# Windowed attention layers on eight cores: the projection ahead of the scores, the cosine product ahead of the maxima

## The diff under test

TensorE's slot begins with the projection of q and k of the new unit and has the scores of the older one behind it. VectorE's slot has the cosine product of the new unit ahead of the maxima and their subtraction of the older one. No operation is added or removed.

```diff
@@ VectorE's slot
                     centre(f)
+                if new is not None:
+                    rotate(new, 0)
                 if soft is not None:
                     soften(soft)
-                if new is not None:
-                    rotate(new, 0)
@@ TensorE's slot
                 n, fills = v_steps(s)
+                if new is not None:
+                    project_qk(new)
                 if soft is not None:
                     score(soft)
-                if new is not None:
-                    project_qk(new)
```

## The computation

```python
q, k, v = split(shift_tokens(x) @ Wqkv[i])          # 16 heads of 64
q, k = l2norm(q) * q_scale, l2norm(k) * k_scale
q = q * cos * scale + rotate_half(q) * sin * scale
k = k * cos / scale + rotate_half(k) * sin / scale
sim = where(mask, -max, q @ k2.T * 8)               # window of 32: own block and the one before
x = (softmax(sim) @ v2) @ Wo[i] + x
x = ffn_layer(shift_tokens(x)) + x
```

## The kernel as it stood

| what | before |
| --- | --- |
| median of 3 executions (lowest, highest) | 970.96 us (959.14 to 972.44) |
| the profiled execution, its span on the slowest core | 962.08 us, 960.5 us |
| TensorE, VectorE, ScalarE, GpSimd busy, share of the span | 87%, 69%, 66%, 40% |
| chain that ended last: TensorE, ScalarE, VectorE, GpSimd | 49%, 7%, 6%, 2% |
| granted TensorE clock of the slowest core, mean | 0.949 |

### Profiler output for the unedited kernel

How to read it: one execution, slowest core, us unless ns; L and a number is a source line. 1 busy time by engine, 2 the same in 40 slices (tenths; PEclk the granted TensorE clock), 3 DMA queues, 4 the chain that set the end, 5 groups by cost and what they waited for, 6 DMA issues and landing times.

```text
span 960.5 us, 24704 instructions; the slowest of 8 cores (947.5 to 960.5 us)
## 1 busy us (share of the span) xinstructions
PE 835.9 (87%) x7532; PEld 502.2 (52%) x7532; DVE 663.0 (69%) x993; ACT 637.7 (66%) x1279; POOL 379.6 (40%) x326
## 2 busy tenths in 40 slices
PE   2286988978699999999999999999999999999984
PEld 1111332322366666666666666666666666666662
DVE  4395666730577888777887768878777878777752
ACT  0302655556667787878777886878878688687842
POOL 9101221312344654445534545345453455434330
PEclk9655999989799999999999999999999999999997
DMA  3353002200244444335333344334443353333310
GB/s 88 86 60 82 2 12 61 66 3 15 88 143 122 122 141 128 90 108 156 114 113 94 114 146 119 113 94 128 134 132 94 100 156 103 98 97 94 103 43 14
DMA packets 71606, 90.59 MB, mean 94 GB/s; under 512 B 12696, under 2 KB 54440, under 8 KB 71224
## 3 DMA queue, kind: packets, MB, share of 16 engines
q1 hardware_dynamic: 71480, 89.02, 32.7%
HBM read 24.35 MB, written 1.71 MB: 27 GB/s over the span
## 4 chain that ended last, share of the span: by engine, by line
PE 49%; issue 7%; ACT 7%; DVE 6%; DMA 2%; POOL 2%; SPq 1%; DVEq 0%; ACTq 0%; POOLq 0%
PE pscore L1117 7%; PE pqk L1094 7%; PE pqk L1170 5%; PE pout L1152 5%; PE pqk L1102 5%; PE pturn L1170 4%; PE pturn L1136 4%; PE py L1162 3%; PE pscore L1111 2%; POOL prob L776 2%; ACT sq L972 1%; DMA rinv<-rinvc 1%; DVE qkn L838 1%; DVE xa L887 1%; SPq L714 1%
## 5 line engine op out<-in xcount | busy, mean ns | idle before, releaser
L776 POOL TENSOR_TENSOR prob<-prob,rec 128x480 f32<-128x480 f32 x96 | 116.4, 1212 | 316.8 <-DVE rec L856 316.8
L772 POOL TENSOR_TENSOR rot<-rot,swp 128x640 f32<-128x640 f32 x96 | 150.7, 1569 | 57.8 <-DVE swp L829 57.8
L426 ACT ACTIVATE a_work<-a_pS 128x640 f32<-128x640 f32 x128 | 88.4, 704 | 109.8 <-PE a_pS L478 107.9
L829 DVE TENSOR_TENSOR rot<-raw,table 128x640 f32<-128x640 f32 x96 | 96.1, 1001 | 62.8 <-ACT raw L973 62.8
L829 DVE TENSOR_TENSOR swp<-swp,table 128x640 f32<-128x640 f32 x96 | 98.6, 1027 | 39.3 <-DMA swp<-raw 38.6
L373 DVE TENSOR_REDUCE a_halfmax<-a_pG 128x1 f32<-128x512 f32 x120 | 79.5, 688 | 42.3 <-PE a_pG L459 40.7
L968 ACT ACTIVATE raw<-pqk,scales 128x320 f32<-128x320 f32 x96 | 50.5, 526 | 86.4 <-PE pqk L1094 86.1
L307 POOL TENSOR_TENSOR a_diag<-a_work,a_misc 128x128 f32<-128x128 f32 x80 | 36.5, 456 | 164.4 <-ACT a_work L426 161.0
L1117 PE MATMUL pscore<-qkn 64*64 64x96 f32 x1920 | 100.9, 249 | 0.0
L1117 PEld LDWEIGHTS pscore<-qkn 64*64 64x64 f32 x1920 | 82.7, 134 | 22.7 <-issue 22.7
L838 DVE SCALAR_TENSOR_TENSOR qkn<-rinv,rot 128x640 f32<-128x640 f32 x96 | 86.0, 896 | 6.8 <-DMA rinv<-rinvc 5.9
(11 more groups left out here) (153 smaller groups left out, 1717.9 us busy)
## 6 DMA issues: line engine op xcount, KB each, us to landing
swp<-raw SPq DMA_DIRECT2D x192, 160.0 KB, 2.1
rinv<-rinvc SPq DMA_DIRECT2D x384, 80.0 KB, 2.1
raw_w<-in_w_qk SPq DMA_DIRECT2D x24, 256.0 KB, 2.9
raw_w<-in_w_v SPq DMA_DIRECT2D x12, 256.0 KB, 3.3
wo<-in_w_oB SPq DMA_DIRECT2D x24, 128.0 KB, 2.3
w<-in_w SPq DMA_DIRECT2D x6, 384.0 KB, 3.4
table<-in_cB SPq DMA_DIRECT2D x1, 1280.0 KB, 7.0
a_kstack<-part_scr SPq DMA_DIRECT2D x6, 192.0 KB
```

Source lines behind the costliest of these rows:

```text
L426: nc.scalar.activation(prob[:, n % NPROB, :].rearrange("p (c n) -> p c n", c=C), chunks((pS0, pS1)[n % 2]), ACT.Exp, scale=SCALE_A).then_i ...
L772: nc.gpsimd.tensor_tensor(rot[:, u % 2, :, :], rot[:, u % 2, :, :], swp[:, u % 2, :, :], ALU.add).then_inc(rotated, 1)
L776: nc.gpsimd.tensor_tensor(prob[:, u % 2, :, :], prob[:, u % 2, :, :], rec[:, u % 2, :].rearrange("p (b o) -> p b o", o=1).broadcast_to([P, ...
L829: nc.vector.tensor_tensor(dst[:, u % 2, :, :], src[:, u % 2, :, :], table[:, which:4:2, cols], ALU.mult).then_inc(done, 1)
```

## On the chip

Slower: a run takes 9.1% more time than it did.

| what | before | after |
| --- | --- | --- |
| median (lowest, highest), 4 executions each | 970.57 us (959.14 to 972.44) | 1055.77 us (1054.45 to 1058.14) |
| ratio after to before, 95% interval | | 1.0905 (1.0847 to 1.0962) |
| span of the profiled execution, slowest core | 960.5 us | 1053.4 us |
| TensorE, VectorE, ScalarE, GpSimd busy, share of the span | 87, 69, 66, 40% | 81, 65, 60, 38% |
| chain that ended last: TensorE, ScalarE, VectorE, GpSimd | 49, 7, 6, 2% | 24, 15, 12, 1% |

A forecast was written before the change was run, and what follows sets the result against it. The prediction took ScalarE's loop to become the bound: 175 us of new idle time less 135 us replaced gives 40 us more, with TensorE's saving lost, for 1008 us, range 975 to 1040 us.

The forecast's parts named there:

- The sum, 40 us: ScalarE's loop in the layers: 175 us of new idle time less 135 us of old, 40 us more.
- The score's wait: TensorE's 14.4 us wait for normalised q and k; projection ahead of the score was to remove 10 to 14 us.
- the other side: ScalarE's queue has slack, TensorE stays the bound and loses most waits: about 948 us; faster by over 2% given 0.09.
- The new idle time: ScalarE idle before the exponentials, behind product, maximum and subtraction: some 1.9 us a slot, 175 us in 92 slots.
- the prediction's slot: One slot of the trace before: last q copy ends 606.02, product 607.01; exponentials could start at about 608.55.
- The old idle time: ScalarE's waits before, 82.0 us for projection, 13.4 for transposes, some 135 with smaller ones; nearly all to be replaced.
- TensorE's next projection waits for the logarithm: TensorE runs ahead no further, as the logarithm stands behind the exponentials; its 10 to 14 us saving is lost.

## Afterwards

### Why the prediction had the direction and missed the size

The prediction said 1008 us, with a range of 975 to 1040; the kernel took 1055.77 us, against 970.57 before. Direction and mechanism held: ScalarE's loop became the bound. The sum, 40 us, was less than half of what it had to be. (970.96 and 40 make 1011; the 3 us down to 1008 are not worked out.)

**The main cause, shown.** The cosine product waits for the new unit's copies of q and k. Placed ahead of the maxima, it makes each slot one serial loop: ScalarE's copies, product, maximum, subtraction, exponentials, logarithm and the rest of ScalarE's queue up to the next copies. (TensorE's next projection, behind the logarithm, held up those copies only 12 times, 14.3 us in all.) A slot grew from 7.09 to 7.97 us; 0.88 us in 96 slots is 85 us. With VectorE's half of the change alone the time was 1087.21 us (ratio 1.119); with TensorE's half alone 970.61 (0.998); with the product of a unit one slot older in the same place, so that nothing there waits for this slot's copies, 967.65 (0.993), though that product was nearly as long, 1.16 us on average against 1.22. The wait is not the whole price either: with the wait ahead of the maxima and the product behind them the kernel took 998.06 us (1.029). Nor do GpSimd's additions, which stretch the product, make the loss: with VectorE's half alone only 17 of 96 products ran beside one and the mean of all 96 was 1.07 us, against 1.00 before, and that kernel was the slowest of these.

**The score's wait, counted as 10 to 14 us saved.** The wait went, but nothing was gained even without the loop. With TensorE's half alone the score waited 3.6 us instead of 14.4, and the projection, now at the slot's head, waited 13.7 us for VectorE's split of the next chunk's stream. The 948 us given for the other side rested on TensorE losing its waits; with its half alone it lost the largest, and the time was 970.61.

**The new idle time, 1.9 us a slot and 175 us in all.** This was too small. ScalarE waited 140.5 us for the subtraction and, just ahead of it in the same stretch, 57.0 us for the transposes, 197.5 us together. From the end of the last copy to the start of the exponentials the prediction's slot gave 2.53 us; after the change it was 2.98 on average, and about 0.4 of the 0.45 us more are the product's length. The product was taken at 0.82 us from one slot of the trace before, in which GpSimd's addition ended 0.11 us after the product's start and cost it nothing. The mean before was already 1.00 us. After the change it was 1.22: 29 products ran beside no instruction of GpSimd and took 0.82 or 0.83 us each, 57 ran beside its addition of the rotated halves and took 1.36 on average (20 of them beside a second instruction of GpSimd as well), and 10 ran beside its subtraction for the next weights alone and took 1.54. In 56 of the 57 the addition had begun first, and VectorE waited for it. One such pair in the timeline after:

```profile
656.03 1.53 POOL L772 TENSOR_TENSOR rot<-rot,swp 128x640 f32<-128x640 f32 x1
656.69 1.55 DVE L829 TENSOR_TENSOR rot<-raw,table 128x640 f32<-128x640 f32 x1 [1.47 <-ACT raw L973]
```

The addition ends at 657.56 and the product at 658.24, 0.68 us later; in all 56 pairs where the addition had begun first the product ended 0.68 to 0.71 us behind it. It goes the other way round as well: with ScalarE's logarithm ahead of the exponentials, 32 additions began during a product, each ended 1.40 to 1.41 us behind it, and they took 2.0 to 2.1 us instead of 1.53. The Trainium skill states on the page "SBUF — State Buffer", section "SBUF: two separate sides", that a VectorE instruction with two SBUF inputs and a GpSimd instruction that reads SBUF take a shared port pair as an exclusive lock for a whole instruction. The constant distances, 0.68 to 0.71 and 1.40 to 1.41 us behind whichever began first, agree with a lock and not with shared bandwidth. 0.40 us a slot in 96 slots is 38 us, an upper bound on what that reading missed: the idle time came out 197.5 - 175 = 22.5 us larger.

**The old idle time, of which the new one was to replace nearly all 135 us.** This is the step that failed. After the change ScalarE still stood idle for 231.2 - 197.5 = 34 us in other waits: 14.3 us for projections (12 times, about once per chunk), 8.7 us for the feed-forward's centring, and small ones. The wait for the transposes, 13.4 us before and among those to be replaced, even grew to 57.0. So the sum was not 175 - 135 = 40 but 231.2 - 141.5 = 90 us, and with slots of equal count 88 us. Of the 50 us missing, 34 are the waits that stayed and 22.5 the new idle time taken too small; 6.5 go the other way, as the old idle time was 141.5 and not 135.

**TensorE's next projection waits for the logarithm, and its saving is lost there.** The wait came, 38.3 us in 39 slots, but there was no saving to lose: TensorE's half alone, with 1.3 us of this wait, gave none. Something came with it that the prediction did not see: behind some of these waits, and of those for VectorE's split of the next stream, TensorE's granted clock fell, in the layers from 1.00 to 0.97 on average. The slot behind one of them, in columns of window, length, busy times of TensorE, its weight loads, VectorE, ScalarE and GpSimd, granted clock, DMA share and GB/s:

```profile
652.00:654.00 2.00, 0.15 (x7) 0.04 (x1) 1.85 (x3) 1.18 (x3) 0.00 (x0) 1.00 0.37 142
...
655.00:656.00 1.00, 1.00 (x12) 0.79 (x13) 0.22 (x1) 1.00 (x4) 1.00 (x1) 0.73 0.00 1
656.00:657.00 1.00, 1.00 (x15) 0.78 (x11) 0.31 (x1) 0.52 (x2) 1.00 (x2) 0.50 0.64 151
657.00:658.00 1.00, 1.00 (x7) 0.96 (x6) 1.00 (x1) 0.00 (x0) 0.56 (x1) 0.50 0.46 113
...
659.00:660.00 1.00, 1.00 (x6) 0.40 (x6) 1.00 (x2) 0.21 (x1) 0.00 (x0) 1.00 0.43 166
```

TensorE stood almost idle from 652 to 654; some 2 us later its clock was at 0.50, the lower of its two levels (1.2 of 2.4 GHz), and the score's 20 matmuls took 1.75 us instead of 1.04. Over the whole span TensorE was busy 852.5 us instead of 835.9 for the same matmuls. Taken as they stand, these busy times put at most 16.6 us on the lower clock; no run took it away by itself.

**What stays open.** How the loss splits between wait, product and GpSimd's lock: the wait alone cost 26 us, and with half the product ahead 19 us came back, but no run kept the new unit's product ahead and removed GpSimd's addition from beside it. A reordering of ScalarE (logarithm, copy of the values and inversion ahead of the exponentials) gave 1065.61 us: the transposes then waited 63.6 us for the division, and a slot took 8.08 us. Why the changed order on TensorE, harmless alone, takes some 30 us off VectorE's half (1087.21 to 1055.77) is told only by waits: the copies waited 59.1 us for the projection with the score ahead and 14.3 with the projection ahead.

### What to carry to other kernels

Before an operation is moved earlier in an in-order queue, follow its wait through every queue behind it until it comes back to itself: if it does so within one step of the pipeline, the sum of that loop can become the new period, as it did here. Work can stand early if what it reads is a step old; the same product in the same place, of the unit before, cost nothing. When idle time is netted against idle time, count only waits that the new one truly covers, and take an operation's length from its mean with the neighbours it will have, not from one slot.

### What the runs showed of the hardware

- GpSimd's 128x640 f32 addition, begun first, kept its 1.53 us (55 of 56 times) when VectorE's product of two f32 SBUF operands fell on it, and the product ended 0.68 to 0.71 us after it; alone the product took 0.82 us. Where the product had begun first it was the addition that waited: it ended 1.40 to 1.41 us after the product, 32 times in one kernel. Whichever began second paid.
- Cutting the product to half its columns did not halve it: 0.48 us against 0.82 alone, and 0.90 against 1.22 in its place ahead of the maxima.
- A collision need not cost the kernel anything: with the older unit's product in the same place, 48 of 96 products ran beside GpSimd's division and took 1.51 us on average, and the kernel was no slower than before.
